# Block-diagonal key features of the memory stage on four 32-row groups of TensorE instead of two 64-row groups

### What does this kernel compute?

```python
def heads(x, W, b, S):                                   # H=256, NH=16, HD=16, FD=64
    return (x @ W.T + b).reshape(B, S, NH, HD).transpose(0, 2, 1, 3)
k = heads(key, Wk, bk, Sk)
v = heads(value, Wv, bv, Sk)
k_prime = jax.nn.relu(jnp.einsum('bhnd,fd->bhnf', k, Wkf))
k_prime = k_prime * attention_mask[:, None, :, None]
kv = jnp.einsum('bhnf,bhne->bhfe', k_prime, v)
k_sum = jnp.sum(k_prime, axis=2)
```

### Which lines change?

A feature product has 32 rows and 128 columns instead of 64 rows and 256 columns: four products, one on each quarter of the rows, replace two, one on each half, and each of the four writes a bank of its own. A bank now holds one row quarter's features for both key tiles of a round, where it held one row half's features of one tile. TensorE signals once a round instead of once a tile. The relus stay four of 512 columns, but all four wait for the whole round, and both feature sums of VectorE wait for all four relus. `feat` and `feat_sum` change their layout to match, so a feature sum reads four stretches of 256 elements; the number of its elements stays.

```diff
-        feat_sum = w_all[0:KP, 0:2, :]
+        feat_sum = w_all[0:KP, 0:2, :].rearrange("p y (a g n) -> p (y a) g n", a=2, n=P)
-        feat = sb("feat", [KP, 2, 2, 2, FG])
+        feat = sb("feat", [KP, 2, 4, 2, 2, P])
...
                 if u == 0:
                     pe.wait_ge(k_lo_ready, Z + 6 * (b + 1))
+                else:
+                    pe.wait_ge(feat_act, Z + 2 * KT * b + 4 * u - 2)
                 for x in range(2):
                     t = 2 * u + x
-                    if u > 0:
-                        pe.wait_ge(feat_act, Z + 2 * KT * b + 4 * u + 2 * x - 4)
                     for g in range(2):
+                        at = (2 * x + g) * P
                         for y, (k, wt) in enumerate(split(k_parts, wf_parts)):
-                            for h in range(2):
-                                r = slice(h * SP, (h + 1) * SP)
-                                ins = pe.matmul(ps[0:KP, bank_of(u, 2 * x + h), g * FH:(g + 1) * FH],
-                                                k[r, g, t * KP:(t + 1) * KP], wt[r, h * FH:(h + 1) * FH],
+                            for r in range(4):
+                                row = slice(r * QUAD, (r + 1) * QUAD)
+                                ins = pe.matmul(ps[0:KP, bank_of(u, r), at:at + P],
+                                                k[row, g, t * KP:(t + 1) * KP], wt[row, r * P:(r + 1) * P],
                                                 start=(y == 0), stop=(y == 2))
-                    ins.then_inc(feat_mm, 1)
+                ins.then_inc(feat_mm, 1)
...
-                                        feat[:, u % 2, x, p % 4 // 2, at:at + P],
+                                        feat[:, u % 2, p % 4, x, p // 4, :],
...
-                                    feat_sum[:, p % 4 // 2, at:at + P],
+                                    feat_sum[:, p % 4, p // 4, :],
...
-                    for x in range(2):
-                        act.wait_ge(feat_mm, Z + KT * b + 2 * u + x + 1)
-                        for h in range(2):
-                            act.activation(feat[:, u % 2, x, h, :], ps[0:KP, bank_of(u, 2 * x + h), :], ACT.Relu) \
-                                .then_inc(feat_act, 1)
+                    act.wait_ge(feat_mm, Z + ROUNDS * b + u + 1)
+                    for r in range(4):
+                        act.activation(feat[:, u % 2, r, :, :, :].rearrange("p x g n -> p (x g n)"),
+                                       ps[0:KP, bank_of(u, r), :], ACT.Relu).then_inc(feat_act, 1)
...
+                    dve.wait_ge(feat_act, Z + 2 * KT * b + 4 * u + 4)
                     for x in range(2):
-                        dve.wait_ge(feat_act, Z + 2 * KT * b + 4 * u + 2 * x + 2)
...
-                            dve.scalar_tensor_tensor(feat_sum[:, :, :], feat[:, u % 2, x, :, :],
-                                                     mask_now[:, t + x:t + x + 1], feat_sum[:, :, :],
+                            dve.scalar_tensor_tensor(feat_sum, feat[:, u % 2, :, x, :, :],
+                                                     mask_now[:, t + x:t + x + 1], feat_sum,
                                                      ALU.mult, ALU.add).then_inc(key_summed, 1)
```

More of the change, by code:

```diff
@@ L1008, in quad_of @@
                 return ps[r:r + VW, 7, at + p // 4 * P:at + (p // 4 + 1) * P]
-            def columns_of(p):
-                return p // 4 * FH + p % 2 * P
             def add_sums(b, u):
@@ L1021, in add_sums @@
                     for p in range(HP):
-                        at = columns_of(p)
                         ins = pe.matmul(quad_of(p, 0), v_now[:, u % 2, x, p, :],
-                                        feat[:, u % 2, x, p % 4 // 2, at:at + P],
+                                        feat[:, u % 2, p % 4, x, p // 4, :],
                                         start=(u == 0 and x == 0 and p < 4), stop=False, skip_group_check=True)
@@ L1208, in sequence @@
                             dve.wait_ge(w_lo_ready, len(weights))
-                            dve.tensor_scalar(feat_sum[:, :, :], feat[:, 0, 0, :, :], mask_now[:, 0:1], None,
+                            dve.tensor_scalar(feat_sum, feat[:, 0, :, 0, :, :], mask_now[:, 0:1], None,
                                               ALU.mult).then_inc(key_summed, 1)
```

### What does the profiler show before the change?

The page is one execution under the profiler, slowest core; times in us unless marked ns, Lnnn a source line. Parts: engine busy times, 40 slices in busy tenths (PEclk is TensorE's granted clock), DMA queues, the critical chain, the costliest instruction groups (busy, mean ns, idle before and its releaser), DMA issues. The chain is left out here.

```text
span 1740.7 us, 29569 instructions
## 1 busy us (share of the span) xinstructions
PE 1534.3 (88%) x11206; PEld 1276.1 (73%) x11206; DVE 1020.5 (59%) x1500; ACT 707.9 (41%) x1261; POOL 196.1 (11%) x210
## 2 busy tenths in 40 slices
PE   5776779898979979977658999999999999998998
PEld 3454557686766768865547899999899999767997
DVE  5554456666887775544556555555556555336665
ACT  2343124454534444423133444544445444324443
POOL 3330003000069700000000000000000000000000
PEclk9998889999998989988878999999999999998999
DMA  5120153211020023310041010101100120023331
GB/s 166 50 58 0 49 178 135 94 40 75 35 107 2 1 89 106 95 35 1 0 143 60 9 63 36 37 36 72 38 37 36 62 69 2 7 67 118 116 106 53
DMA packets 27787, 108.12 MB, mean 62 GB/s; under 512 B 5670, under 2 KB 7846, under 8 KB 23142
## 3 DMA queue, kind: packets, MB, share of 16 engines
q1 hardware_dynamic: 24486, 98.24, 16.6%
q0 software_dynamic: 2624, 7.77, 1.5%
q10 hardware_dynamic: 560, 0.46, 0.1%
HBM read 106.00 MB, written 0.46 MB: 61 GB/s over the span
## 5 line engine op out<-in xcount | busy, mean ns | idle before, releaser
L1871 PE MATMUL psum<-a_r_hi,a_p_store 125*128 125x256 f32 x1344 | 259.9, 279 | 3.7 <-issue 3.0
L1871 PEld LDWEIGHTS psum<-a_r_hi,a_p_store 125*128 125x128 f32 x1344 | 215.9, 188 | 10.6 <-issue 3.6
L2019 ACT CAST a_p_store<-psum 125x512 fp32r<-125x512 f32 x168 | 98.5, 586 | 290.8 <-PE psum L1887 290.7
L2145 DVE TENSOR_TENSOR a_p_store<-psum,a_p_store 125x512 fp32r<-125x512 f32 x168 | 116.2, 691 | 163.5 <-ACT a_p_store L2019 163.5
L1871 PE MATMUL psum<-a_r_lo,a_p_store 125*128 125x256 f32 x672 | 186.4, 277 | 0.0
L1102 ACT ACTIVATE c_feat<-psum 125x512 f32<-125x512 f32 x192 | 99.2, 604 | 93.1 <-PE psum L1000 93.1
L1848 PE MATMUL psum<-a_t_hi,a_q_hi 128*128 128x500 f32 x336 | 131.7, 448 | 3.0 <-issue 3.0
L1213 DVE SCALAR_TENSOR_TENSOR c_w_all<-c_feat,c_mask_now,c_w_all 125x1024 f32<-125x1024 f32 x88 | 116.9, 1328 | 28.4 <-ACT c_feat L1102 26.2
L1871 PEld LDWEIGHTS psum<-a_r_lo,a_p_store 125*128 125x128 f32 x672 | 126.8, 189 | 6.2
L2123 DVE TENSOR_REDUCE a_neg_max<-psum 128x1 f32<-128x1500 f32 x56 | 96.4, 1721 | 30.1 <-DVE a_inv L2137 20.7
L1848 PE MATMUL psum<-a_t_lo,a_q_hi 128*128 128x500 f32 x336 | 104.7, 393 | 0.0
(11 more groups left out here) (344 smaller groups left out, 3595.2 us busy)
## 6 DMA issues: line engine op xcount, KB each, us to landing
m_w<-in_m_pack SPq DMA_DIRECT2D x64, 448.0 KB, 3.3
c_ctx_t<-in_ctx_t SPq DMA_DIRECT2D x8, 1500.0 KB, 6.3
c_ctx_r<-in_ctx_r SPq DMA_DIRECT2D x8, 1500.0 KB
a_raw<-in_ctx_t SPq DMA_DIRECT2D x8, 1500.0 KB
a_raw<-in_ctx_r SPq DMA_DIRECT2D x8, 1500.0 KB
a_w<-in_a_w SPq DMA_DIRECT2D x32, 256.0 KB, 2.7
w_o<-in_w_o SPq DMA_DIRECT2D x1, 2048.0 KB, 15.1
f_w<-in_f_w SPq DMA_DIRECT2D x2, 1024.0 KB, 6.0
```

The costliest lines, as they stand in the source:

```text
L1871: ins = pe.matmul(ps[:, 7, 0:D], p[:, t, :], v[:, t, :], start=(t == 0 and m == 0), stop=(t == KT - 1 and m == 2))
L2019: act.copy(p_hi[:, 4 * u:4 * u + 4, :].rearrange("p t n -> p (t n)"), ps[0:KP, 6, :]).then_inc(p_hi_ready, 1)
L2145: dve.tensor_tensor(p_lo[:, p4, :].rearrange("p t n -> p (t n)"), ps[0:KP, 6, :], p_hi[:, p4, :].rearrange("p t n -> p (t n)").bitcast(F32 ...
```

### How long did it take before?

| what | before |
|---|---|
| median of 3 runs (lowest to highest) | 1758.44 us (1757.82 to 1759.22) |
| the profiled execution, its own time | 1742.47 us |
| its span | 1740.7 us |
| PE busy in the span | 1534.3 us (88%) |
| DVE busy | 1020.5 us (59%) |
| ACT busy | 707.9 us (41%) |
| window 400 to 500 us, inside the memory stage: PE, DVE, ACT busy | 90.45, 74.38, 47.60 us |

### What was expected?

The prediction took TensorE to fill a middle round of 4.23 us. 8 sequences times 1.6 us of later key sums, and about 1 us for the rounds, gave 14 us more: 1772 us, between 1752 and 1828.

### What happened to the run time?

The kernel now needs 1.5% more time.

The kernel took 1785.90 us (1777.17 to 1788.72, 4 runs) against 1758.16 us before: 1.0148 of the time before, 95% interval 1.0113 to 1.0184.

What follows compares the result with a forecast made beforehand.

Steps and rivals of the forecast that it cites:

- The products save almost nothing: TensorE's features: four products of 128 columns pass in about 0.11 us, so TensorE saves 0.1 us a round.
- The end of each sequence, +1.6 us: At a sequence's end the key sums, which wait for VectorE, come 1.6 us later, uncovered, in 8 sequences.
- the forecast's bad case: Feature products: 128 float32r columns take four cycles each, 0.21 us a group, about +65 us, 1823 us; chance about a third.
- The rounds cost about 1 us in all: Middle rounds: values wait for VectorE's read two rounds back, 4.26 us a round as before; about 1 us for all rounds.
- a group in 0.06 us: Feature products at half a pair's time, VectorE's wait partly hidden: 4.0 us a round, 1749 us; chance of faster 0.14.

### Why was the prediction right, and what it undersized?

The forecast was 1772 us, 14 us slower, in a range of 1752 to 1828. The kernel took 1785.90 us, 27.7 us or 1.48% slower (1.13 to 1.84%), so the loss was twice what the forecast had said. That the range held it is in part luck: its upper end came from products at four cycles a column, which did not happen, and not from the waiting.

The main cause is waiting, not the products. The change has TensorE signal its features once a round instead of once a tile, so that all four relus and both feature sums start later. With this late signal alone, on the old products, banks and layouts, the kernel took 1788.71 us against 1755.77, 1.88% slower (1.06 to 2.70%). In the profiled stage TensorE's idle time grew by 24.0 of the 28.3 us.

**The products save almost nothing: right, with its reason now known.** The forecast took the pace of the trace's nearest products, 0.11 us for four of 128 columns, and a saving of 0.1 us a round. Four 32-row products took 0.109 us where two 64-row products had taken 0.118, and features took 1.46 us instead of 1.60. The forecast left open why. It is the weight load: with 64 keys loaded instead of 125 a group took 0.06 us, with half the columns streamed still 0.11. The Trainium skill, TensorE: Matmul & The Clock Gate, "LDWEIGHTS (loading the stationary operand)", puts a load at its columns divided by 1.2, in ns, whatever its rows: by estimate 104 ns for 125 columns and 53 for 64. The trace agrees within 7 ns, with 109 and 60 ns a group, whose four loads start within 10 ns of each other. The Trainium skill's TensorEngine Tiling (Array Packing), "When to Use Tiling", offers four-way row tiling for a contraction of 32; here it made the features' group 1.08 times faster, as measured.

**The end of each sequence, +1.6 us: right.** The forecast said that the key sums at a sequence's end come 1.6 us later with nothing to cover it. `key_sums` starts 6.49 us after the last features' start instead of 4.89 us. `add_sums` waits 0.78 us longer for the relus (1.29 us, before 0.51) and `key_sums` 0.98 us longer for the feature sums (1.57, before 0.59), less the 0.14 us that the features save. Over eight sequences it came to 11.0 us, where 12.8 had been forecast, because in the 6th sequence VectorE's other work set the end before as well.

**Float32r products of 128 columns at four cycles a column, the forecast's bad case: did not happen.** A group would have taken 0.21 us; it took 0.109.

**The rounds cost about 1 us in all: undersized, this is the step that failed.** The forecast saw the right loop: TensorE writes the values of a later round into bank 3 only when VectorE has read the values there, and VectorE reads them only behind both feature sums, which now start later. It reckoned 4.26 us a round, as before, and so no loss. Measured were 16.0 us more between the features of the rounds, in all eight sequences. The loss has four parts:

- The loop closes over two rounds, and its time was reckoned slightly short: from the end of the features to the next values 5.57 us passed instead of 5.4, and two rounds took 8.71 us (4.09 and 4.62), not 8.52.
- The first two rounds were forgotten. TensorE has less to do in the first, so both took 7.47 us before. The loop gets shorter by less, since only its first feature sum is short: 3.08 and 5.17, 8.25 us. Together an undisturbed sequence lost 0.8 to 0.9 us in its rounds.
- The slack was worth more than the average round shows. In the 5th, 6th and 8th sequence the rounds lost 3.6, 5.3 and 2.8 us, 11.8 of the 16.0. VectorE does extra work there for a later stage, or runs slower beside GpSimd. Before, that went into idle time and the 5th and 8th sequences kept about 20.3 us. After, VectorE lies inside the loop, so its extra work adds to the round.
- The forecast had no term for TensorE's clock. After the change it was granted at half level for longer: 58.0 us of the stage against 27.3 before, and in the rounds of these three sequences for 3.4, 13.0 and 3.4 us, where before it was granted in full. TensorE's unchanged work in the stage took 10.0 us more busy time. How much of that is in the 16.0 us was not isolated, but the clock is not needed for the loss: with the late signal alone it was granted in full in the rounds of the 5th and 8th sequence, and they still lost 2.6 and 2.4 us.

That the loop is the cause of the rounds' loss is shown by taking it away: with VectorE reading the next values ahead of the feature sums, the intervals of an undisturbed sequence fell from 21.06 to 19.44 us, below the 20.20 of before, and the kernel took 1762.28 us against 1755.77, still 0.51% slower (0.17 to 0.84%), with the end of a sequence at 6.49 us as in the change.

**Could a group in 0.06 us have won?** Not clearly. In a run with half the keys cut from two of six rounds, which gave those rounds such a group, the interval fell by 0.57 us once and by 0.03 the next time, because the loop held the second. The loss at the end of a sequence would have stayed. That is argued from two rounds, not measured on a whole kernel.

### What carries over to other kernels?

Before splitting a product into row groups, look at what the group is paced by: with 125 weights loaded for 128 streamed columns the load is nearly as long as the old products, and the split gave 0.109 us for 0.118. Merging two signals into one is a cost of its own: add up the loop through the engines behind, over as many rounds as its buffers allow and with the first round, the last round and the rounds with extra work by themselves. Where a bank's reader stands in line behind other work on its engine, that work is part of the loop; reading the bank first took it out here.

### What did the runs show of the hardware?

- Four loads and products on four row quarters pass in 0.06 us when 64 keys are loaded, 15 ns a pair; so the 27 ns a pair of the sums' products (32 columns loaded, four column groups) is no floor of issue.
- A load's time goes with its columns and not its rows: its record is 0.18 us for 125 columns with 32, 64 and 128 rows, and 0.13 us for 64 columns with 32 rows. The loads of different row groups run side by side: the four of a group start 3 ns apart, and the next four follow after 0.109 us.
- VectorE's feature sum took the same time on four stretches of 256 elements as on 1024 in a row (1309 and 1328 ns over the stage, 1285 ns in both in the third sequence).
- TensorE's granted clock was at half level (1.2 GHz instead of 2.4) for 58.0 us between the first keys and the last `key_sums`, and for 27.3 us before. The run with only the late signal had 47.8 us and the one with the values read first 47.8 us too, in stages of 395.67 and 375.40 us, so this count does not follow the loss.
